# A three-layer interaction network on 8 cores: VectorE's low parts of two units two products later, a direct half and a sum put elsewhere

## The chip, the cores and the metric

The kernel runs on all 8 NeuronCores of one Trainium2 chip as one program. Each core takes 256 of the 2048 batch rows and no core waits for another. The metric is the device time of the slowest core in microseconds (us); the times of several runs and one profiled execution are given.

## The reference, cut to what matters

For each batch row, 39 table rows of 16 numbers are gathered into `x`. Three layers follow. Each forms all products of a field of `x` with a field of `h`, contracts them with weights, and applies a bias and relu. Half of the output of layers 0 and 1 is the next `h`; the other half is "direct", and goes only into the sums over the 16 numbers. A small three-layer tower ends it.

```python
h = x                                   # (B, 39, 16)
for i, S in enumerate([128, 128, 128]):
    Wr = Ws[i].reshape(39, h.shape[1], S)
    out = relu(einsum('bfd,bgd,fgs->bsd', x, h, Wr) + bs[i][None, :, None])
    if i != 2:
        h, direct = out[:, :64], out[:, 64:]
    else:
        direct = out
    outs.append(direct)
z = sum(concatenate(outs, axis=1), axis=-1)          # (B, 256)
h = relu(concatenate([z, dense_ctx], axis=1) @ W_top1 + b_top1)
y = relu(h @ W_top2 + b_top2) @ W_top3
```

## The kernel before

A core works through 9 tiles of batch rows: tile 0 and tile 8 have 16 rows (256 columns, a column being one of the 16 numbers of one row), tiles 1 to 7 have 32 rows (512 columns). Layer 0 uses 7 chunks of products of up to 117 partitions; layers 1 and 2 use 20 chunks of 128.

The chunks of a layer are cut into **units** by a hand-written table (`PLAN`); below, u0, u1, ... are the units of a layer in order. Three kinds exist:

- `full`: VectorE makes the products, TensorE multiplies them in fp32 (two passes per chunk).
- `pool`: VectorE makes the products (z_pool, three buffers); ScalarE rounds them to a high part (z_hi_pool); GpSimd subtracts and leaves the low part (z_lo_pool); TensorE does three cheaper multiplications per chunk (high by high, high by low, low by high).
- `own`: the same, but the products lie in one single PSUM buffer (z_own), and VectorE itself makes the low part (`make_lo`, z_lo_own). The next own product needs the last low part done.

The 10 units of layer 1 are own, pool, pool, own, full, pool, pool, own, full, pool. The 10 of layer 2 are pool, pool, full, pool, own, full, pool, own, full, pool. The order of the contraction on TensorE is that of `contractions`: the high part of each unit in turn, each low part three units behind.

The tile loop of each engine is written out by hand and fixed. In **pass j** every engine does layer 1 of tile j, layer 0 of tile j+1 and layer 2 of tile j. All engines work through their instructions in order and wait on semaphores.

What VectorE does behind a product is set in `products`: the low part of an own unit is "owed" and made behind the next product. Because layer 2's second half needs the second half of `h`, u6 of layer 2 waits for ScalarE's relu steps 4 to 7 of layer 1 (`out1`).

ScalarE, in layer 2, rounds the 8 split units, and behind each rounding it does the steps of `LATE_FINISH`: "h2" steps 4 to 7 are the relus of the second half of layer 1's output (four writes of 32 partitions into `bank`), "h2" 8 is layer 1's direct half, "h1" 0 to 7 are the same relus of layer 0's output for the next tile, "h1" 8 its direct half. "h2" steps 0 to 3 stand ahead of layer 2.

The sums over 16 numbers are VectorE's (`sum_tile`, a TENSOR_REDUCE into `tower`): `sum_layers01(j)` behind layer 2 of tile j, `sum_layer2(j-1)` ahead of layer 2 of tile j. The 64 + 64 partitions that `sum_layers01` reads have two buffers (`direct01[:, j % 2]`).

Of the kernel before, what the change touches and what calls it, by code (L numbers as in the profile page):

```python
# [44 lines left out]
LAST = TILES - 1  # L45
# [13 lines left out]
QUARTERS = P // QUARTER  # L59
# [24 lines left out]
LO_BEHIND = 3  # L84
EARLY_LO = 2

Z_RING = {"pool": 3, "own": 1}
HI_RING = {"pool": 4, "own": 4}
LO_RING = {"pool": 3, "own": 2}
# [3 lines left out]

H1_A, H1_B, X_AGAIN, H2_A, H2_B = range(5)
LATE_FINISH = ((("h2", 4),), (("h2", 5),), (("h2", 6), ("h2", 7)), (("h2", 8), ("h1", 0)),
               (("h1", 1), ("h1", 2)), (("h1", 3), ("h1", 4), ("h1", 5)), (("h1", 6), ("h1", 7), ("h1", 8)))
FINISHES = 2 * QUARTERS + 1


# [21 lines left out]
def kind_of(layer, u):  # L121
    return PLAN[layer][u][1]
# [76 lines left out]
def lo_on_vector(j, layer, u):  # L199

    return kind_of(layer, u) == "own" or (kind_of(layer, u) == "pool" and unit_no(j, layer, u) < EARLY_LO)
# [25 lines left out]
def build(nc, t):  # L227
    with ExitStack() as ctx:
# [275 lines left out]
        @block.vector  # L504
        def _(dve):

            nc.vector.memset(w0_mirror[:, 0, :], 0.0).then_inc(pad_zero, 1)
            dve.wait_ge(w_loaded[0], 16 * 3)

            r = slice(0, PAIR_ROWS)  # L510
            nc.vector.tensor_tensor(w_raw[0][r, :, :], w_raw[0][r, :, :], w0_mirror[r, :, :],
                                    ALU.add).then_inc(w0_added, 1)
            dve.wait_ge(w0_added, 1)

            def weights_lo(layer, first=0, end=None):

                r = slice(0, P if layer else PAIR_ROWS)
                for done, u in enumerate(split_units(layer)):
                    if u < first or (end is not None and u >= end):
                        continue  # L520
                    _, c0, c1 = units(layer)[u]
                    slots = weight_slots(layer, c0, c1)
                    dve.wait_ge(w_hi_made[layer], done + 1)
                    nc.vector.tensor_tensor(w_lo[layer][r, slots, :], w_raw[layer][r, c0:c1, :],
                                            w_hi[layer][r, slots, :].bitcast(F32), ALU.subtract
                                            ).then_inc(w_lo_made[layer], 1)

            weights_lo(0)
            weights_lo(1)
            weights_lo(2, end=len(W2_FIRST_UNITS))  # L530

            def products(j, layer, owed=None):

                r = slice(0, P if layer else PAIR_ROWS)
                p = plan_at(j, layer)
                for u, c0, c1 in units(p):
                    if layer == 0 and c0 == first_pairs(j):
                        dve.wait_ge(pairs_loaded, 16 * PAIR_GROUPS * (j + 1))
                    for part, (first_slot, end) in enumerate(FIRST_WIDE):
                        if j == 0 and layer == 1 and c0 == first_slot:  # L540
                            dve.wait_ge(first_wide_loaded[part], 16 * QUARTERS)
                    if j and layer == 1 and c0 == 0:
                        dve.wait_ge(wide_loaded[j % WIDE_RING], 16 * QUARTERS * ((j + j % 2) // 2))
                    if layer and c0 in (0, X_SLOTS):
                        finished = 2 * QUARTERS if c0 else QUARTERS
                        dve.wait_ge(out0 if layer == 1 else out1, FINISHES * j + finished)
                    n, kind = unit_no(j, layer, u), kind_of(p, u)
                    if layer:
                        fields = wide_of(j, c0 % X_SLOTS, (c1 - 1) % X_SLOTS + 1)
                        which = (H1_A, H1_B)[c0 >= X_SLOTS] if layer == 1 else (H2_A, H2_B)[c0 >= X_SLOTS]  # L550
                        h = h_bank[h_place(j, which)]
                    else:
                        fields = chunks_of(x_pairs, j, c0, c1)
                        h = h_bank[h_place(j - 1, X_AGAIN)]
                    fields = fields.rearrange("p (c n) -> p c n", n=COLS[j])
                    by = h[r, 0:COLS[j]].unsqueeze(1).to_broadcast([r.stop, c1 - c0, COLS[j]])
                    if kind == "full":
                        if n >= FULL_RING:
                            dve.wait_ge(used[kind], n + 1 - FULL_RING)
                        out = z_full[r, n % FULL_RING, 0:c1 - c0, 0:COLS[j]]  # L560
                    else:
                        if n >= Z_RING[kind]:
                            dve.wait_ge(lo_made[kind], n + 1 - Z_RING[kind])
                        out = z_of(kind, n)[r, 0:c1 - c0, 0:COLS[j]]
                    nc.vector.tensor_tensor(out, fields, by, ALU.mult).then_inc(made[kind], 1)  # L565
                    if owed:
                        make_lo(dve, *owed)
                    owed = (j, layer, u) if kind != "full" and lo_on_vector(j, layer, u) else None
                return owed

            def sum_tile(source, k, j):

                nc.vector.tensor_reduce(tower[:, k, FIRST_ROW[j]:FIRST_ROW[j + 1]],
                                        source.rearrange("p (b d) -> p b d", d=DIM), AX.X, ALU.add
                                        ).then_inc(sums[k], 1)

            def sum_layer2(j):
                dve.wait_ge(out2, j + 1)
                sum_tile(direct2[:, 0:COLS[j]], 1, j)

            def sum_layers01(j):
                dve.wait_ge(out0, FINISHES * (j + 1))
                dve.wait_ge(out1, FINISHES * (j + 1))
                sum_tile(direct01[:, j % 2, 0:COLS[j]], 0, j)

            dve.wait_ge(x_again_made, 1)
            dve.wait_ge(first_pairs_loaded, 16 * PAIR_GROUPS)
            products(0, 0)

            for j in range(TILES):  # L590
                if j == 0:
                    wait_weights(dve, [0])
                owed = products(j, 1)
                if j == 0:
                    weights_lo(2, first=len(W2_FIRST_UNITS))
                if j < LAST:
                    dve.wait_ge(first_pairs_loaded, 16 * PAIR_GROUPS * (j + 2))
                    dve.wait_ge(x_again_made, j + 2)
                    owed = products(j + 1, 0, owed)
                if j:  # L600
                    sum_layer2(j - 1)
                if owed:
                    make_lo(dve, *owed)
                owed = products(j, 2)
                if owed:
                    make_lo(dve, *owed)
                sum_layers01(j)
            sum_layer2(LAST)

        @block.tensor  # L610
# [124 lines left out]
        def _(act):  # L735
            def copy_x(j):

                act.wait_ge(base_loaded, 16 * PAIR_GROUPS * (j + 1))
                if j >= 2:
                    wait_z_made(act, j - 2, 2)  # L740
                nc.scalar.activation(h_bank[h_place(j - 1, X_AGAIN)][0:PAIR_ROWS, 0:COLS[j]], x_base[:, 0:COLS[j]], ACT.Copy).then_inc(x_again_made, 1)
# [94 lines left out]
            for j in range(TILES):  # L836
                for i, u in enumerate(split_units(1)):
                    if i == COPY_X_AT and j < LAST:
                        copy_x(j + 1)
                    if i == FINISH2_AT and j:  # L840
                        finish2(j - 1)
                    round_z(j, 1, u)
                    if w2_owed:
                        weight_hi(2, w2_owed.pop(0))
                while w2_owed:
                    weight_hi(2, w2_owed.pop(0))
                if j < LAST:
                    for u in split_units(0):
                        round_z(j + 1, 0, u)
                for step in range(QUARTERS):  # L850
                    finish(j, 1, step)
                for i, u in enumerate(split_units(2)):
                    round_z(j, 2, u)
                    for what, step in LATE_FINISH[i]:
                        if what == "h2":
                            finish(j, 1, step)
                        elif j < LAST:
                            finish(j + 1, 0, step)
                        elif step == 0:
                            top1_relu(0)  # L860
# [61 lines left out]
```

## Time and profile before

| | |
|---|---|
| median of 3 runs | 393.24 us (392.16 to 393.84) |
| the profiled execution | 393.87 us; its slowest core, core 5, spans 392.2 us, and 1.7 us lie around it |
| spans of cores 0 to 4 | 385.0, 384.8, 386.0, 381.8, 385.0 us |
| spans of cores 5 to 7 | 392.2, 390.2, 391.0 us |
| TensorE (PE) busy | 327.6 us, 84% |
| VectorE (DVE) busy | 281.8 us, 72% |
| ScalarE (ACT) busy | 244.8 us, 62% |
| GpSimd (POOL) busy | 259.5 us, 66% |

All rows below are of core 5. Its span has three parts. Up to 116.56 us are the loads, the weights, and passes 0 and 1. From 116.56 to 312.16 us are five equal stretches of 39.12 us, from the end of pass 1 to the end of pass 6. The rest is pass 7, the short pass 8 and the tower. The busy share of TensorE in the middle part is 94%, and the granted clock there is 1.00, which is the 2.4 GHz level.

### The profile page before, as it was taken

What the parts mean: (1) busy time and instruction counts of PE and PEld (TensorE: products, weight loads), DVE (VectorE), ACT (ScalarE), POOL (GpSimd) and SP (SyncE); (2) the same over time, 40 slices, a digit from 0 to 9 for tenths busy, and PEclk for the clock granted to TensorE, in tenths of its full rate; (3) what the DMA queues carried; (4) which work ended last, traced back from release to release, by engine and by line L of the source; (5) the groups of instructions that cost most, each with busy time, mean ns of one, the idle gap of its engine ahead of it and who ended that gap; (6) DMA issues with size and microseconds to landing.
All of it is one profiled execution on the core that took longest, in us unless ns stands there. A gap on an engine that the chain in (4) does not pass through costs nothing.

```text
span 392.2 us, 4946 instructions; the slowest of 8 cores (381.8 to 392.2 us)
## 1 busy us (share of the span) xinstructions
PE 327.6 (84%) x1201; PEld 215.1 (55%) x1201; DVE 281.8 (72%) x299; ACT 244.8 (62%) x368; POOL 259.5 (66%) x181
## 2 busy tenths in 40 slices
PE   0054287988899999999999999999999999799997
PEld 0033274755455655565556555655565556468696
DVE  1411386795888978897889798979897988597420
ACT  0610746862886588658865886588658864875722
POOL 4775076779589888987898878765866476447320
PEclk9985596999999999999999999999999999899998
DMA  7664599499749937937193729362923050000000
GB/s 202 172 108 102 140 169 201 42 244 181 148 110 177 186 86 150 213 48 190 38 211 51 176 57 202 50 178 53 200 43 101 16 119 2 0 0 2 2 0 2
DMA packets 22945, 42.89 MB, mean 109 GB/s; under 512 B 15445, under 2 KB 17710, under 8 KB 20818
## 3 DMA queue, kind: packets, MB, share of 16 engines
q1 hardware_dynamic: 17622, 38.33, 46.2%
q0 software_dynamic: 2560, 0.66, 3.2%
q10 hardware_dynamic: 2735, 3.58, 3.2%
q8 instruction: 11, 0.18, 0.2%
q14 instruction: 17, 0.14, 0.1%
HBM read 41.89 MB, written 0.97 MB: 109 GB/s over the span
## 4 chain that ended last, share of the span: by engine, by line
PE 32%; ACT 24%; issue 16%; DMA 12%; DVE 8%; SPq 6%; POOL 1%; ACTq 0%; DVEq 0%; POOLq 0%
PE bank L651 13%; ACT bank L771 11%; PE bank L640 11%; ACT z_hi_pool L750 7%; PE bank L628 6%; DMA x_rows<-embedding_rows 6%; DVE z_pool L565 5%; DMA x_pairs<-x_rows 4%; ACT z_hi_own L750 3%; SPq L452 2%; ACT direct L761 2%; DMA embedding_rows<-in_tables,table_row 2%; SPq L458 2%; PE bank L687 1%; DVE z_own L565 1%
## 5 line engine op out<-in xcount | busy, mean ns | idle before, releaser
L367 POOL TENSOR_TENSOR z_lo_pool<-z_pool,z_hi_pool 128x1024 fp32r<-128x1024 f32 (+4 forms) x96 | 182.0, 1902 | 84.6 <-ACT z_hi_pool L750 72.0
L651 PE MATMUL bank<-z_full,w_full 128*128 128x512 f32 (+6 forms) x318 | 133.7, 557 | 0.0
L750 ACT ACTIVATE z_hi_pool<-z_pool 128x1024 fp32r<-128x1024 f32 (+4 forms) x98 | 83.5, 861 | 75.1 <-DVE z_pool L565 72.6
L771 ACT ACTIVATE bank<-bank,b 32x512 f32<-32x512 f32 (+1 forms) x144 | 86.1, 598 | 35.5 <-remote 19.4
L565 DVE TENSOR_TENSOR z_pool<-x_wide,bank 128x1024 f32<-128x1024 f32 (+2 forms) x90 | 84.2, 952 | 19.3 <-ACT bank L771 19.3
L404 POOL DMA_INDIRECT embedding_rows<-in_tables,table_row x80 | 76.9, 961 | 29.8 <-DVE z_lo_pool L367 14.1
L651 PEld LDWEIGHTS bank<-z_full,w_full 128*128 128x128 f32 (+3 forms) x318 | 60.5, 193 | 46.2 <-issue 41.4
L640 PE MATMUL bank<-z_hi_pool,w_hi 128*128 128x512 f32 (+5 forms) x169 | 72.7, 434 | 15.0 <-ACT z_hi_pool L750 14.0
L565 DVE TENSOR_TENSOR z_full<-x_wide,bank 128x1536 f32<-128x1536 f32 (+5 forms) x45 | 70.6, 1569 | 3.0 <-PE bank L651 3.0
L367 DVE TENSOR_TENSOR z_lo_own<-z_own,z_hi_own 128x1024 fp32r<-128x1024 f32 (+4 forms) x53 | 50.3, 949 | 30.1 <-ACT z_hi_own L750 29.7
L640 PE MATMUL bank<-z_hi_pool,w_lo 128*128 128x512 f32 (+5 forms) x169 | 62.7, 375 | 0.0
L628 PE MATMUL bank<-z_lo_pool,w_hi 128*128 128x512 f32 (+5 forms) x169 | 60.5, 426 | 1.0 <-POOL z_lo_pool L367 1.0
L640 PE MATMUL bank<-z_hi_own,w_hi 128*128 128x512 f32 (+3 forms) x88 | 35.2, 403 | 20.8 <-ACT z_hi_own L750 20.8
L640 PEld LDWEIGHTS bank<-z_hi_pool,w_hi 128*128 128x128 f32 (+2 forms) x169 | 32.5, 192 | 35.4 <-issue 31.3
L750 ACT ACTIVATE z_hi_own<-z_own 128x1024 fp32r<-128x1024 f32 (+4 forms) x53 | 42.6, 804 | 8.4 <-DVE z_own L565 6.9
L565 DVE TENSOR_TENSOR z_own<-x_wide,bank 128x1024 f32<-128x1024 f32 (+2 forms) x45 | 41.1, 913 | 9.3 <-ACT bank L771 9.3
L628 PEld LDWEIGHTS bank<-z_lo_pool,w_hi 128*128 128x128 f32 (+2 forms) x169 | 31.3, 189 | 15.6 <-issue 11.4
L640 PEld LDWEIGHTS bank<-z_hi_pool,w_lo 128*128 128x128 f32 (+2 forms) x169 | 32.8, 194 | 7.9 <-issue 3.8
L640 PEld LDWEIGHTS bank<-z_hi_own,w_hi 128*128 128x128 f32 (+1 forms) x88 | 17.1, 194 | 32.2 <-issue 30.1
L640 PE MATMUL bank<-z_hi_own,w_lo 128*128 128x512 f32 (+3 forms) x88 | 33.1, 379 | 0.0
L628 PE MATMUL bank<-z_lo_own,w_hi 128*128 128x512 f32 (+3 forms) x88 | 26.8, 370 | 0.0
L565 DVE TENSOR_TENSOR z_full<-x_pairs,bank 117x1536 f32<-117x1536 f32 (+2 forms) x11 | 15.5, 1408 | 11.6 <-DMA x_pairs<-x_rows 9.7
(38 smaller groups left out, 158.5 us busy)
## 6 DMA issues: line engine op xcount, KB each, us to landing
x_wide<-x_rows SPq DMA_DIRECT2D x28, 640.0 KB
x_pairs<-x_rows SPq DMA_DIRECT2D x21, 390.0 KB
x_pairs<-x_rows SPq DMA_DIRECT2D x21, 156.0 KB
top<-in_W ACTq DMA_DIRECT2D x2, 1280.0 KB
x_base<-x_rows SPq DMA_DIRECT2D x21, 78.0 KB
embedding_rows<-in_tables,table_row POOLq DMA_INDIRECT x80
x_wide<-x_rows SPq DMA_DIRECT2D x4, 320.0 KB
x_pairs<-x_rows SPq DMA_DIRECT2D x6, 195.0 KB
```

The lines of the kernel that those rows point to most:

```text
L367: eng.tensor_tensor(lo[r], z_of(kind, n)[r, m, cols], hi[r].bitcast(F32), ALU.subtract).then_inc(lo_made[kind], 1)
L404: pool.indirect_dma_start(out=rows[:, j % AHEAD, g * DIM:(g + 1) * DIM], out_offset=None, in_=t["tables"], in_offset=bass.IndirectOffsetOn ...
L452: sp.dma_start(chunks_of(x_pairs, j, c0, c1)[g * FIELDS:(g + 1) * FIELDS], window(j, shift(0, g), [[COLS[j], FIELDS]], c0, c1)).then_inc(d ...
L458: sp.dma_start(wide_of(j, t0, t1)[q * QUARTER:(q + 1) * QUARTER], window(j, q * X_SLOTS, [[0, QUARTER]], t0, t1)).then_inc(done, 16)
L565: nc.vector.tensor_tensor(out, fields, by, ALU.mult).then_inc(made[kind], 1)
L628: ins = nc.tensor.matmul(acc[:, cols], w_of[r, w, :], z[r, c - c0, :], start=False, stop=(final and c == c1 - 1))
L640: nc.tensor.matmul(acc[:, cols], part[layer][r, w, :], z_hi[kind][r, n % HI_RING[kind], c - c0, cols], start=(c == 0 and part is w_hi), st ...
L651: ins = nc.tensor.matmul(acc[:, cols], w_of, z_full[r, n % FULL_RING, c - c0, cols], start=(c == 0), stop=(final and c == c1 - 1))
L687: ins = nc.tensor.matmul(top2_bank[m][:, cols], wt2[:, k, m * P:(m + 1) * P], act1[:, k, cols], start=(k == 0), stop=(k == steps - 1))
L750: nc.scalar.activation(z_hi[kind][r, n % HI_RING[kind], m, 0:COLS[j]], z_of(kind, n)[r, m, 0:COLS[j]], ACT.Copy).then_inc(hi_made[kind], 1)
L761: nc.scalar.activation(direct01[half, j % 2, cols], acc[HALF:P, cols], ACT.Relu, bias=bias[HALF:P, :]).then_inc(done, 1)
L771: nc.scalar.activation(h[q * QUARTER:(q + 1) * QUARTER, cols], acc[src, cols], ACT.Relu, bias=bias[src, :]).then_inc(done, 1)
```

## The change

The edits, in the order in which they stand in the diff:

1. `LO_TWO_LATER` names u0 of layer 1 and u4 of layer 2, both own units. `products` makes their low part behind the second product that follows them, and no longer behind the first.
2. `LATE_FINISH` loses its last step, ("h1", 8). The direct half of layer 0 of tile j is done in layer 1 of pass j, behind the rounding of u0. So it stands behind one rounding that it stood ahead of.
3. `sum_layers01(j-1)` moves from the end of pass j-1 to pass j, behind `sum_layer2(j-1)` and ahead of layer 2.
4. The last tile's `sum_layers01` stays where it was.

```diff
+LO_TWO_LATER = ((1, 0), (2, 4))
+
...
-               (("h1", 1), ("h1", 2)), (("h1", 3), ("h1", 4), ("h1", 5)), (("h1", 6), ("h1", 7), ("h1", 8)))
+               (("h1", 1), ("h1", 2)), (("h1", 3), ("h1", 4), ("h1", 5)), (("h1", 6), ("h1", 7)))
+DIRECT0_AT = 1
...
                     nc.vector.tensor_tensor(out, fields, by, ALU.mult).then_inc(made[kind], 1)
-                    if owed:
+                    if owed and (owed[1] != layer or owed[1:] not in LO_TWO_LATER or u >= owed[2] + 2):
                         make_lo(dve, *owed)
-                    owed = (j, layer, u) if kind != "full" and lo_on_vector(j, layer, u) else None
+                        owed = None
+                    if kind != "full" and lo_on_vector(j, layer, u):
+                        if owed:
+                            make_lo(dve, *owed)
+                        owed = (j, layer, u)
...
                 if j:
                     sum_layer2(j - 1)
+                    sum_layers01(j - 1)
                 if owed:
                     make_lo(dve, *owed)
                 owed = products(j, 2)
                 if owed:
                     make_lo(dve, *owed)
-                sum_layers01(j)
+            sum_layers01(LAST)
             sum_layer2(LAST)
...
                     if i == COPY_X_AT and j < LAST:
                         copy_x(j + 1)
+                    if i == DIRECT0_AT and j:
+                        finish(j, 0, 2 * QUARTERS)
```

The instructions of TensorE, GpSimd and SyncE stand as before. On VectorE, from u5 of layer 2 of tile 2 to the first units of layer 1 of tile 3 (a line number is 3 higher after the change up to the products, 7 or 8 higher behind them), there stood:

```order
L565 TENSOR_TENSOR z_full<-x_wide,bank 128x1536
L367 TENSOR_TENSOR z_lo_own<-z_own,z_hi_own 128x512
L565 TENSOR_TENSOR z_pool<-x_wide,bank 128x1024
L565 TENSOR_TENSOR z_own<-x_wide,bank 128x1024
L565 TENSOR_TENSOR z_full<-x_wide,bank 128x2048
L367 TENSOR_TENSOR z_lo_own<-z_own,z_hi_own 128x1024
L565 TENSOR_TENSOR z_pool<-x_wide,bank 128x1024
L573 TENSOR_REDUCE tower<-direct 128x32
L565 TENSOR_TENSOR z_own<-x_wide,bank 128x512
L565 TENSOR_TENSOR z_pool<-x_wide,bank 128x1024
L367 TENSOR_TENSOR z_lo_own<-z_own,z_hi_own 128x512
L565 TENSOR_TENSOR z_pool<-x_wide,bank 128x1024
```

and now stand:

```order
L568 TENSOR_TENSOR z_full<-x_wide,bank 128x1536
L568 TENSOR_TENSOR z_pool<-x_wide,bank 128x1024
L370 TENSOR_TENSOR z_lo_own<-z_own,z_hi_own 128x512
L568 TENSOR_TENSOR z_own<-x_wide,bank 128x1024
L568 TENSOR_TENSOR z_full<-x_wide,bank 128x2048
L370 TENSOR_TENSOR z_lo_own<-z_own,z_hi_own 128x1024
L568 TENSOR_TENSOR z_pool<-x_wide,bank 128x1024
L568 TENSOR_TENSOR z_own<-x_wide,bank 128x512
L568 TENSOR_TENSOR z_pool<-x_wide,bank 128x1024 x2
L370 TENSOR_TENSOR z_lo_own<-z_own,z_hi_own 128x512
L568 TENSOR_TENSOR z_own<-x_wide,bank 128x1024
```

The low part of u4 (128x512, the first L367) now comes behind the product of u6, the reduction is gone from between the layers, and layer 1's first low part comes behind the products of both u1 and u2.

Still on VectorE, between layer 0 of the next tile and layer 2, there stood:

```order
L565 TENSOR_TENSOR z_own<-x_pairs,bank 117x1024
L565 TENSOR_TENSOR z_full<-x_pairs,bank 117x1536
L367 TENSOR_TENSOR z_lo_own<-z_own,z_hi_own 117x1024
L573 TENSOR_REDUCE tower<-direct 128x32
L565 TENSOR_TENSOR z_pool<-x_wide,bank 128x512
```

and now stand:

```order
L568 TENSOR_TENSOR z_own<-x_pairs,bank 117x1024
L568 TENSOR_TENSOR z_full<-x_pairs,bank 117x1536
L370 TENSOR_TENSOR z_lo_own<-z_own,z_hi_own 117x1024
L580 TENSOR_REDUCE tower<-direct 128x32 x2
L568 TENSOR_TENSOR z_pool<-x_wide,bank 128x512
```

The reduction of `direct01` has come in here, behind that of layer 2 (both read a tile named direct...).

On ScalarE, at the end of layer 2 and the start of the next layer 1, there stood:

```order
L750 ACTIVATE z_hi_pool<-z_pool 128x1024
L771 ACTIVATE bank<-bank,b 32x512 x2
L761 ACTIVATE direct<-bank,b 64x512
L750 ACTIVATE z_hi_own<-z_own 128x512
L750 ACTIVATE z_hi_pool<-z_pool 128x1024 x2
```

and now stand:

```order
L758 ACTIVATE z_hi_pool<-z_pool 128x1024
L779 ACTIVATE bank<-bank,b 32x512 x2
L758 ACTIVATE z_hi_own<-z_own 128x512
L769 ACTIVATE direct<-bank,b 64x512
L758 ACTIVATE z_hi_pool<-z_pool 128x1024 x2
```

The direct half (64x512) and the rounding of u0 of layer 1 have changed places.

## Rows read from the trace of the kernel before

In the rows in order of time the columns are the start (us from the start of the span), the time from start to end (us), the engine, the line, the operation, out<-in by name, the shapes and the count, and in brackets how long the engine sat idle before it and who ended that. PE is TensorE, DVE is VectorE, ACT is ScalarE, POOL is GpSimd.

**Rows 1.** Busy time of each engine in two stretches (us, busy us, clock, DMA).

```profile
116.56:312.16 195.60, 183.83 (x616) 113.29 (x615) 169.06 (x156) 141.38 (x185) 149.39 (x91) 1.00 0.59 122
...
340.00:344.00 4.00, 4.00 (x10) 2.45 (x10) 2.70 (x3) 3.87 (x6) 4.00 (x2) 0.59 0.00 0
```

**Rows 2.** The chain that ended last, passes 4 and 5 (start us, us, what).

```profile
233.91 0.68 DVE tower L573
...
241.22 2.27 PE bank L640 x8
```

**Rows 3.** VectorE in order of time, passes 4 and 5.

```profile
226.16 0.69 DVE L367 TENSOR_TENSOR z_lo_own<-z_own,z_hi_own 128x512 fp32r<-128x512 f32 x1 [1.31 <-ACT z_hi_own L750]
226.77 1.21 DVE L565 TENSOR_TENSOR z_pool<-x_wide,bank 128x1024 f32<-128x1024 f32 x1
...
231.64 1.23 DVE L367 TENSOR_TENSOR z_lo_own<-z_own,z_hi_own 128x1024 fp32r<-128x1024 f32 x1 [0.33 <-ACT z_hi_own L750]
232.78 1.21 DVE L565 TENSOR_TENSOR z_pool<-x_wide,bank 128x1024 f32<-128x1024 f32 x1
...
238.66 1.21 DVE L565 TENSOR_TENSOR z_pool<-x_wide,bank 128x1024 f32<-128x1024 f32 x1
...
258.17 1.82 DVE L565 TENSOR_TENSOR z_pool<-x_wide,bank 128x512 f32<-128x512 f32 x2 [1.93 <-ACT bank L771]
```

**Rows 4.** ScalarE in order of time, same stretch.

```profile
225.39 0.60 ACT L750 ACTIVATE z_hi_own<-z_own 128x512 fp32r<-128x512 f32 x1
...
226.73 0.64 ACT L771 ACTIVATE bank<-bank,b 32x512 f32<-32x512 f32 x1
228.13 1.06 ACT L750 ACTIVATE z_hi_pool<-z_pool 128x1024 fp32r<-128x1024 f32 x1 [0.76 <-DVE z_pool L565]
...
231.49 1.99 ACT L771 ACTIVATE bank<-bank,b 32x512 f32<-32x512 f32 x3
234.14 1.06 ACT L750 ACTIVATE z_hi_pool<-z_pool 128x1024 fp32r<-128x1024 f32 x1 [0.66 <-DVE z_pool L565]
...
237.91 1.06 ACT L750 ACTIVATE z_hi_pool<-z_pool 128x1024 fp32r<-128x1024 f32 x1
240.02 1.06 ACT L750 ACTIVATE z_hi_pool<-z_pool 128x1024 fp32r<-128x1024 f32 x1 [1.05 <-DVE z_pool L565]
241.16 1.03 ACT L750 ACTIVATE z_hi_own<-z_own 128x1024 fp32r<-128x1024 f32 x1
```

**Rows 5.** TensorE in order of time, same stretch.

```profile
226.13 0.47 PE L640 MATMUL bank<-z_hi_own,w_hi 128*128 128x512 f32 x1 [0.54 <-ACT z_hi_own L750]
...
231.61 0.47 PE L640 MATMUL bank<-z_hi_own,w_hi 128*128 128x512 f32 x1 [0.36 <-ACT z_hi_own L750]
...
232.85 3.59 PE L651 MATMUL bank<-z_full,w_full 128*128 128x512 f32 x8
...
238.59 0.40 PE L640 MATMUL bank<-z_hi_own,w_hi 128*128 128x512 f32 x1
...
241.22 0.47 PE L640 MATMUL bank<-z_hi_pool,w_hi 128*128 128x512 f32 x1 [0.95 <-ACT z_hi_pool L750]
...
242.33 0.47 PE L640 MATMUL bank<-z_hi_own,w_hi 128*128 128x512 f32 x1
...
243.33 0.39 PE L628 MATMUL bank<-z_lo_own,w_hi 128*128 128x512 f32 x1
```

**Rows 6.** TensorE in layer 2 of pass 7, where it waits for nothing.

```profile
344.43 0.40 PE L640 MATMUL bank<-z_hi_own,w_hi 128*128 128x512 f32 x1
...
349.30 0.39 PE L640 MATMUL bank<-z_hi_own,w_hi 128*128 128x512 f32 x1
...
350.43 1.88 PE L651 MATMUL bank<-z_full,w_full 128*128 128x512 f32 x4
```

**Rows 7.** GpSimd in order of time, layer 2 of pass 4.

```profile
230.17 2.42 POOL L367 TENSOR_TENSOR z_lo_pool<-z_pool,z_hi_pool 128x1024 fp32r<-128x1024 f32 x1
```

**Rows 8.** VectorE in pass 1, at layer 0 of tile 2.

```profile
96.58 1.23 DVE L565 TENSOR_TENSOR z_own<-x_pairs,bank 117x1024 f32<-117x1024 f32 x1 [4.22 <-DMA x_pairs<-x_rows]
```

## The prediction, made before the changed kernel ran

> **What bounds the kernel now.** I read the busy times first. The middle of the span is five equal passes: 195.6 us for five, so 39.12 us each, and TensorE is busy for 183.83 of them, 94%, at a granted clock of 1.00 [rows 1]. TensorE is the bound, but 2.36 us of each pass it is idle. The chain of waits says where: at the hand-over from layer 2 to the next layer 1 it leaves TensorE and runs over VectorE and ScalarE. It passes through the reduction at 233.91, which nobody there needs, and comes back to TensorE at 241.22 [rows 2]. So I read that hand-over engine by engine, in order of time.
>
> TensorE waits four times in a pass. Two waits (before u1 and before u4 of layer 2, the last 0.54 us [rows 5]) hang on relus of layer 1, which the change leaves alone. The other two are 0.36 us before u7 of layer 2 (231.61) and 0.95 us before u2 of layer 1 (241.22) [rows 5]. Those the change reaches.
>
> **The low part of u4, two products later.** Before, VectorE waits for the rounding of u4, makes its low part at 226.16 and only then the product of u6 at 226.77 [rows 3]. ScalarE is through with the direct half and one relu (226.73 + 0.64, and 0.03 to the next) at 227.40, then idles 0.76 us until 228.13 [rows 4]. All that u6's product needs is the relu that ends where the rounding of u4 begins, 225.39. One hand-over costs about 0.15 us (226.77 + 1.21 = 227.98, ScalarE starts at 228.13). So the product runs from 225.53 to 226.74, and ScalarE takes it at 227.40: **0.73 us earlier**. VectorE's low part of u4 follows at 226.66 and u7's product at 227.27 (1.13 and 0.61 behind). Both are early enough: ScalarE comes to u7 behind u6's rounding and two relus, at 229.8, and TensorE takes u4's low part only behind u7.
>
> TensorE then no longer waits before u7. How long the same stretch takes without a wait stands in pass 7: 4.87 us from the start of u4 to that of u7 and 1.13 us for the five matmuls up to the full u8, 0.226 each [rows 6]. In the middle passes the two are 5.48 and 1.24 [rows 5]. Four matmuls behind a wait take 1.00 (242.33 to 243.33), not 0.90, so a wait costs 0.10 on top of its idle time. u4 still waits, so u7 starts at 226.13 + 4.87 + 0.10 = 231.10; its rounding, used at once at 231.61 before, is now usable 0.73 earlier, at 230.88. The full u8 starts at 232.23, **0.62 us earlier**, and layer 1's u0 at 238.59 - 0.62 = 237.97.
>
> **The direct half, the reduction and the low part of u0.** The rounding of u9 hangs on the low part of u7 at 231.64 and the product at 232.78 [rows 3]; these move by 0.73, so ScalarE starts it at 233.41. ScalarE has been free since 232.8. The same six operations follow, in another order, so u1 is rounded at 237.91 - 0.73 = 237.18; u0 is now ahead of the direct half: u9's 1.08 and two relus of 0.67 later, from 235.83 to 236.45.
>
> The reduction at 233.91 takes 0.60 us of VectorE; without it, and with the low part of u0 postponed, the products of layer 1 follow each other: u0 at 233.18, u1 at 233.78, u2 at 234.91, ended at 236.12. Before, u2's product started at 238.66, and ScalarE idled 1.05 us for it until 240.02. Now ScalarE rounds u2 directly behind u1, at 238.26, done at 239.32. VectorE makes u0's low part at 236.61 and u3's own product at 237.23, done at 238.45; ScalarE rounds that from 239.34 to 240.37.
>
> On TensorE, u1 of layer 1 starts at 238.42 (its rounding is done at 238.24, plus 0.14: just in time), and would be through at 239.32. u2 is usable at 239.46: start there, four matmuls in 1.00. u3 is usable at 240.51, 1.00 more: the low part of u0 starts at **241.51, where it started at 243.33** [rows 5]. The gain of a hand-over is **1.82 us**. From there to the end of layer 1 TensorE waited for nothing; VectorE and ScalarE are about 2.0 us earlier there (u5's product needs u3's low part, which came with u3's rounding at 241.16, now at 239.34), more than TensorE's 1.82, so no new wait.
>
> **Where the moved reduction goes.** It lands where VectorE sits idle for 1.93 us, ahead of u0 of layer 2 at 258.17 [rows 3]. VectorE arrives there some 2.0 us earlier and the relus 1.8, so about 1.5 us of cover is left behind its 0.60: nothing. Without cover it would cost 0.60 a pass, 3.6 in all.
>
> **GpSimd** keeps its order. Layer 1's u2 product needs a z_pool buffer, freed by the low part of u6, which ends at 230.17 + 2.42 = 232.59 [rows 7], 2.3 us before 234.91. SyncE and its transfers keep their order too; what they bring is wanted up to 2 us earlier in pass 2 and 11 us in pass 7.
>
> **The sum.** The hand-over with full tiles on both sides occurs at the ends of passes 1 to 6: 6 x 1.82 = **10.9 us**. I count none at the end of pass 0: VectorE waits 4.22 us in pass 1 for x_pairs, until 96.58 [rows 8], and swallows what was won before. None in pass 7, where TensorE runs without a wait from u4 on [rows 6], nor in the short pass 8. There the reduction of tile 7 now stands later, between layer 1 of tile 8 and the tower's first matmuls; I count nothing for it, and at most its 0.60 us once. The profiled execution goes from 393.87 to 383.0; it stands 0.63 above the median, so the median goes from 393.24 to **382.3**.
>
> The bounds of a hand-over are its plain idle time, 0.36 + 0.95 = 1.31 (7.9 us in all, 385.4), and what TensorE would gain if ScalarE were never late there: fourteen plain matmuls of 0.226 behind 237.97 end at 241.13, 2.20 before 243.33 (13.2 in all, 380.0). I take 1.82, since ScalarE's row is written out step by step and ends between the two.
>
> The Trainium skill (Perfetto Trace Analysis, Tensor Engine Instruction) says that a matmul's end in the profile is estimated and only its start is observed. The trace agrees: matmuls 0.40 us long start 0.226 apart. Going by ends and the idle time between them the sum would be 7.9; by starts it is 10.9.
>
> **Rivals.**
>
> *Only the visible idle time comes back* (the restart cost stays, or ScalarE is late by a few tenths at u2 and u3): 7.9 us, 385.3. For it: u1, u7 and u2 are met with margins of 0.04, 0.2 and below zero. Against it: pass 7 shows the pace without waits [rows 6].
>
> *One of the two waits stays*, by a late buffer or transfer. If layer 1's u2 is still late, a hand-over gives the 0.62 of u7 alone, 3.7 us, 389.5. For it: GpSimd and the transfers have less room in every pass. Against it: the 2.3 us of GpSimd [rows 7].
>
> *The transfers bound the passes.* The wait of 4.22 us in pass 1 [rows 8] comes again in later passes, since they are asked for earlier. All gain is given back: 393. Against it: in the five middle passes VectorE waits for none, and the transfer engines are busy 0.59 of the time [rows 1].
>
> *Slower: TensorE's clock.* A TensorE at 97% instead of 94% could be granted less. In pass 7 there is a stretch of 4 us at 0.59, which loses 4 x 0.41 = 1.6 us [rows 1]. The point from which this decides is 22 us at the lower level, 1.2 GHz, half of which eats the 10.9. With 6.5 us of each of six passes there, the loss is 19.5 and the time 402. Against it: 195.6 us at 1.00 [rows 1].
>
> The Trainium skill (TensorE: Matmul & The Clock Gate, the part on the clock gate) says that a current limit lowers the clock of a die once several of its cores run dense matmuls. Here all eight ran them, at 1.00: the trace disagrees, and I leave it a small chance.
>
> **How the numbers follow.** Forecast 0.57; visible idle only 0.19; one wait stays 0.12; transfers 0.08; clock 0.04. The range must reach to the visible-idle case with the spread of the start-up (the three runs differ by 1.7 us): 379.8 to 387.0 holds 0.8. A measurement of this kernel tells about 0.5%, 2 us, from no change. Faster: the first three, 0.88; same: 0.08; slower: 0.04.
>
> **What would show each step.** In the changed profile, the product of u6 stands ahead of u4's low part and ScalarE has no idle time before u6's rounding. TensorE's wait before u7 of layer 2 is gone, and its 0.95 before u2 of layer 1 is 0.15 or less. The passes take 37.3 us instead of 39.12. VectorE idles about 1.5 us ahead of layer 2, and no reduction is on the chain. The prediction is wrong if a new wait of TensorE appears in layer 1, if passes of 37.8 us or more are seen, or if the clock in them is below 1.00.

## The result, and the profile of the changed kernel

The changed kernel takes **382.2 us** (median of 7 runs, 380.32 to 382.8) and the kernel before 395.38 us in the runs beside it (392.16 to 395.94). The ratio is **0.967, 95% interval 0.963 to 0.972**. Forecast were 382.3 us, in a range of 379.8 to 387.0. That the two times lie 0.1 us apart is partly luck: the forecast started from 393.24, the median of three runs, and took 10.9 us off; the passes gave 11.8, and the medians differ by 13.2. Ratios leave out executions in which one die was slower than the other (in the longest of the changed kernel, run again below, 418.54 us, cores 0 to 3 showed a granted clock of 0.79 to 0.83 and the other four 0.96), while medians hold all executions.

The profiled execution took 380.32 us. Its slowest core is core 3 with a span of 378.8; the others span 372.7 to 377.2. All rows below are of core 3 unless said otherwise. TensorE is now busy for 324.8 us (86%), VectorE 284.1 (75%), ScalarE 243.7 (64%), GpSimd 259.8 (69%).

To measure a pass I take one event that comes once in each: the start of the four relus with which ScalarE ends layer 1. In order of time (start us, us, engine, line, what), the first and the last of seven on ScalarE:

```profile
95.55 2.64 ACT L779 ACTIVATE bank<-bank,b 32x512 f32<-32x512 f32 x4
...
319.42 2.65 ACT L779 ACTIVATE bank<-bank,b 32x512 f32<-32x512 f32 x4 [3.00 <-PE bank L636]
```

Six passes lie between them, 223.87 us. Three stretches of the same core (us, length, busy us of PE, PEld, DVE, ACT and POOL, granted clock, DMA share, GB/s): the first of the six, one in the middle, and what follows the last.

```profile
95.55:133.76 38.21, 37.96 (x121) 24.26 (x122) 36.36 (x35) 28.13 (x39) 30.62 (x20) 0.91 0.81 153
...
208.00:245.17 37.17, 36.16 (x125) 22.77 (x124) 33.87 (x32) 28.15 (x38) 31.40 (x20) 1.00 0.62 129
...
319.42:378.80 59.38, 53.32 (x263) 41.03 (x261) 30.31 (x41) 33.05 (x64) 21.81 (x15) 0.91 0.00 1
```

The reader is to see three things. A middle pass takes 37.15 us (37.12 to 37.22 on all cores), where it took 39.12 [rows 1]: **1.97 us gained** (core by core 1.88 to 1.98, since the other cores took 39.07 to 39.12 before). TensorE is busy for 97% of it, at a granted clock of 1.00, the 2.4 GHz level. And the first pass of this core is 1.06 us longer at a mean granted clock of 0.91; core 0 has 37.11 there at 1.00. Such a dip is not new: see the clock rival below.

The 13.55 us between the two profiled executions (393.87 and 380.32) divide as follows. The six passes give 10.85 (234.72 before on core 5, 223.87 now; 11.8 on cores without the dip of the clock). Core 3 reaches the first mark 3.32 us sooner than core 5 did, which is start-up: on core 3 itself that mark stood at 88.42 before. The last part is 0.77 longer (58.61 and 59.38), and 0.15 less lies around the span. So the change is worth 6 x 1.97 = 11.8 us, and the interval of the ratio (11 to 14.5 us) holds that.

The chain that ended last, by engine, on the page:

```profile
PE 57%; ACT 12%; DMA 12%; issue 8%; SPq 7%; DVE 2%; POOL 1%; ACTq 0%; DVEq 0%; POOLq 0%
```

Before it had 32% on TensorE, 24% on ScalarE and 8% on VectorE. No reduction stands on it any more.

Now the hand-over, against [rows 3 to 5]. The rounding of u4 began at 225.39 and begins here at 217.20, so 8.19 us are to be taken off the prediction's times. VectorE:

```profile
210.86 1.82 DVE L568 TENSOR_TENSOR z_pool<-x_wide,bank 128x512 f32<-128x512 f32 x2 [1.54 <-ACT bank L779]
...
217.34 1.22 DVE L568 TENSOR_TENSOR z_pool<-x_wide,bank 128x1024 f32<-128x1024 f32 x1 [0.68 <-POOL z_lo_pool L370]
218.48 0.68 DVE L370 TENSOR_TENSOR z_lo_own<-z_own,z_hi_own 128x512 fp32r<-128x512 f32 x1
...
225.58 2.35 DVE L568 TENSOR_TENSOR z_pool<-x_wide,bank 128x1024 f32<-128x1024 f32 x2
228.78 0.69 DVE L370 TENSOR_TENSOR z_lo_own<-z_own,z_hi_own 128x512 fp32r<-128x512 f32 x1 [0.85 <-ACT z_hi_own L758]
```

ScalarE:

```profile
217.20 0.60 ACT L758 ACTIVATE z_hi_own<-z_own 128x512 fp32r<-128x512 f32 x1
...
218.53 0.64 ACT L779 ACTIVATE bank<-bank,b 32x512 f32<-32x512 f32 x1
219.19 1.06 ACT L758 ACTIVATE z_hi_pool<-z_pool 128x1024 fp32r<-128x1024 f32 x1
...
225.21 1.06 ACT L758 ACTIVATE z_hi_pool<-z_pool 128x1024 fp32r<-128x1024 f32 x1 [0.66 <-issue]
...
228.97 2.01 ACT L758 ACTIVATE z_hi_pool<-z_pool 128x1024 fp32r<-128x1024 f32 x2
231.00 1.03 ACT L758 ACTIVATE z_hi_own<-z_own 128x1024 fp32r<-128x1024 f32 x1
```

TensorE:

```profile
214.22 0.47 PE L648 MATMUL bank<-z_hi_pool,w_hi 128*128 128x512 f32 x1 [0.48 <-ACT z_hi_pool L758]
...
217.94 0.47 PE L648 MATMUL bank<-z_hi_own,w_hi 128*128 128x512 f32 x1 [0.54 <-ACT z_hi_own L758]
...
222.90 0.39 PE L648 MATMUL bank<-z_hi_own,w_hi 128*128 128x512 f32 x1
...
231.18 0.42 PE L648 MATMUL bank<-z_hi_pool,w_hi 128*128 128x512 f32 x1
...
232.18 0.47 PE L648 MATMUL bank<-z_hi_own,w_hi 128*128 128x512 f32 x1
...
233.19 0.39 PE L636 MATMUL bank<-z_lo_own,w_hi 128*128 128x512 f32 x1
```

The product of u6 (217.34) stands ahead of the low part of u4 (218.48), and ScalarE goes from the relu at 218.53 to u6's rounding at 219.19 without idle time. TensorE reaches u7 (222.90) without a wait, and u2 of layer 1 (231.18) too. Two waits are left, 0.48 and 0.54 us, both in layer 2, which the change does not reach. One name is to be read with care: the wait ahead of 217.34 is put down to GpSimd. In four other passes of this same core the wait is as long (0.67 or 0.68 us) and the profile names ScalarE's relu. Here that relu ends at 217.17 (two relus of 1.32 from 215.85), 0.17 ahead of the product, while GpSimd's low part runs until 217.35 (2.41 from 214.94), past the product's start. So the relu is the releaser here as well.

### The profile page after: what moved, and what is told of

Same layout as the page of the kernel before. It is cut to its first block, busy times and chain, and to the rows that moved or that the text cites. A ratio compares the mean times of both kernels' runs of the same rounds, so it can differ in the third digit from the quotient of the medians.

```text
span 378.8 us, 4946 instructions; the slowest of 8 cores (372.7 to 378.8 us)
## 1 busy us (share of the span) xinstructions
PE 324.8 (86%) x1201; PEld 217.1 (57%) x1201; DVE 284.1 (75%) x299; ACT 243.7 (64%) x368; POOL 259.8 (69%) x181
## 4 chain that ended last, share of the span: by engine, by line
PE 57%; ACT 12%; DMA 12%; issue 8%; SPq 7%; DVE 2%; POOL 1%; ACTq 0%; DVEq 0%; POOLq 0%
PE bank L659 24%; PE bank L648 20%; PE bank L636 11%; ACT bank L779 8%; DMA x_rows<-embedding_rows 6%; DMA x_pairs<-x_rows 4%; ACT z_hi_pool L758 3%; SPq L455 3%; SPq L461 2%; DMA embedding_rows<-in_tables,table_row 2%; PE bank L695 1%; DVE z_pool L568 1%; ACT z_hi_own L758 1%; PE bank L682 1%; SPq L449 1%
## 5 line engine op out<-in xcount | busy, mean ns | idle before, releaser
L758 ACT ACTIVATE z_hi_pool<-z_pool 128x1024 fp32r<-128x1024 f32 (+4 forms) x98 | 82.6, 859 | 59.6 <-DVE z_pool L568 55.2
L568 DVE TENSOR_TENSOR z_own<-x_wide,bank 128x1024 f32<-128x1024 f32 (+2 forms) x45 | 41.3, 917 | 11.8 <-ACT bank L779 10.0
```

Of the source, the lines that this page charges most:

```text
L758: nc.scalar.activation(z_hi[kind][r, n % HI_RING[kind], m, 0:COLS[j]], z_of(kind, n)[r, m, 0:COLS[j]], ACT.Copy).then_inc(hi_made[kind], 1)
```

## The experiments

Theory A is the prediction's account: a piece of the change is worth what it takes from TensorE's waits by the steps above, and work under other cover is worth nothing. Theory B is in each run the rival that its expectation names. The judged number is the length of a middle pass, the same on all cores within 0.1 us (leaving out the first of the six and the odd long pass of the last section). Where no core is named, rows are of core 3. Where a run is shown once, its total time is within the spread of the start-up, and only the pass is used.

| kernel | edit | middle pass, us | A | B | time, us |
|---|---|---|---|---|---|
| before | | 39.12 | | | 395.38 |
| changed | | 37.15 | 37.3 | | 382.2 |
| reduction_alone | the sums only | 39.09 | 39.12 | 38.5 | 396.09, once |
| u4_alone | u4's low part only | 38.36 | 38.4 | 38.5 | 389.79, two runs |
| u0_alone | u0's low part only | 38.16 | 38.2 | 37.8 or less | 389.08, once |
| lo_alone | both low parts | 37.42 | 37.4 | 38.4 | 386.11 |
| moves_alone | direct half and sums | 38.38 | 38.3 | 37.8 | 392.69 |
| all_but_direct | changed, direct half back | 37.42 | 37.42 | 37.15 | 386.71, once |
| all_but_reduction | changed, sums back | 37.15 | 37.15 | 37.8 | 385.1, once |
| two_more_sums | changed, 1.2 us more in the cover | 37.13 | 37.15 | 38.35 | 386.03, once |
| four_more_sums | changed, 2.4 us more in the cover | 37.88 | 38.0 | 39.55 | 386.8, once |
| u4_rounded_early | changed, u4 rounded sooner | 36.46 | 36.3 | 37.0 to 37.2 | 378.68 |

**The two low parts without the rest** (lo_alone), against the kernel before:

```diff
+LO_TWO_LATER = ((1, 0), (2, 4))
...
-                    if owed:
+                    if owed and (owed[1] != layer or owed[1:] not in LO_TWO_LATER or u >= owed[2] + 2):
```

> Only the two low parts come two products later; the direct half and the reduction stay where they were before the change. A middle pass took 39.12 us before and 37.15 us after the whole change. Theory A (what is worth something is only what the products of u6 of layer 2 and u2 of layer 1 wait for): the reduction left in place costs nothing, since the product of u2 still ends 1.4 us before ScalarE comes to it; the direct half left in place makes the rounding of u0, its low part and so u3's product 0.33 us too late for ScalarE: 37.4 us a pass, 10.3 us less than before in the six passes. Theory B (each thing taken off the chain is worth its own duration): the reduction (0.60) and the direct half (0.69) come back: 38.4 us a pass.

Measured: 386.11 us (385.33 to 387.84) beside 395.32, ratio 0.973 (0.965 to 0.980), passes of 37.42. That is 1.70 of the 1.97. TensorE has one wait left at the hand-over, before u3 of layer 1:

```profile
234.78 0.47 PE L646 MATMUL bank<-z_hi_own,w_hi 128*128 128x512 f32 x1 [0.17 <-ACT z_hi_own L756]
```

**The sums alone** (reduction_alone), against the kernel before:

```diff
                     sum_layer2(j - 1)
+                    sum_layers01(j - 1)
...
-                sum_layers01(j)
+            sum_layers01(LAST)
```

> Only sum_layers01 moves ahead of layer 2. Theory A: u0's product of layer 1 starts 0.60 us earlier and then waits in ScalarE's queue, VectorE's low part of u0 still comes at the end of u0's rounding: a middle pass stays at 39.12 us, the chain merely runs over something else. Theory B: the reduction stands on the chain with 0.68 us in each pass, so a pass takes 38.5 us.

Measured: 39.09 us, so at most 0.03 a pass against core 5; the seven other cores of the kernel before show 39.07 to 39.12 themselves, so no gain is seen at all. Yet the reduction stood on the chain of waits before [rows 2]. VectorE shows why it is worth nothing. First the kernel before (core 5), then this one (core 5): the low part of u0 of layer 1.

```profile
238.05 0.69 DVE L367 TENSOR_TENSOR z_lo_own<-z_own,z_hi_own 128x512 fp32r<-128x512 f32 x1 [1.74 <-ACT z_hi_own L750]
```

```profile
233.52 0.69 DVE L367 TENSOR_TENSOR z_lo_own<-z_own,z_hi_own 128x512 fp32r<-128x512 f32 x1 [2.33 <-ACT z_hi_own L751]
```

The 0.60 us taken away ahead of it come back as a wait for ScalarE, 1.74 to 2.33. Here ScalarE comes to u0's rounding behind u9, two relus and the direct half, and VectorE's two products were ready long before. TensorE's waits are those of before, 0.36 and 0.95 us.

**The direct half and the sums, without the low parts** (moves_alone), against the kernel before:

```diff
-               (("h1", 1), ("h1", 2)), (("h1", 3), ("h1", 4), ("h1", 5)), (("h1", 6), ("h1", 7), ("h1", 8)))
+               (("h1", 1), ("h1", 2)), (("h1", 3), ("h1", 4), ("h1", 5)), (("h1", 6), ("h1", 7)))
+DIRECT0_AT = 1
```

> The direct half and the reduction move, the low parts stay one product behind. Theory A: u0 of layer 1 is rounded 0.71 us earlier, so its low part and the product of u2 are, TensorE's wait before u2 falls from 0.95 to about 0.2 and the one before u7 of layer 2 (0.36) stays: 38.3 us a pass, 4.7 us less in six. Theory B: 0.60 and 0.69 off the chain, 37.8 us a pass.

Measured: 392.69 us (388.64 to 420.59, six runs; with so wide a spread the time says little) and passes of 38.38: 0.74 gained. The wait before u7 of layer 2 is the 0.36 of before, and that before u2 of layer 1 has shrunk:

```profile
235.93 0.47 PE L642 MATMUL bank<-z_hi_pool,w_hi 128*128 128x512 f32 x1 [0.23 <-ACT z_hi_pool L752]
```

Of its 0.95 us, 0.72 are gone. The direct half takes 0.68 with 0.03 to the next, so u0's rounding comes 0.71 sooner, and with it the low part and the product of u2 behind it.

**Each low part by itself** (u4_alone, u0_alone). In the first the table holds u4 only, in the second u0 only; nothing else is changed from the kernel before.

```diff
+LO_TWO_LATER = ((2, 4),)
```

```diff
+LO_TWO_LATER = ((1, 0),)
```

> Only the low part of u4 of layer 2 comes two products later. Theory A: ScalarE loses its 0.76 us of idle time before u6, everything behind it moves by 0.73, TensorE's wait before u7 of layer 2 goes, the one before u2 of layer 1 stays at about 0.9: 38.4 us a pass. Theory B: the 0.60 us of the low part: 38.5 us a pass; A and B do not differ here, the run gives the share of u4.

> Only the low part of u0 of layer 1 comes two products later. Theory A: ScalarE's wait of 1.05 us before u2 of layer 1 goes and TensorE's of 0.95 with it; u3 is now late by some 0.3; the wait before u7 of layer 2 stays: 38.2 us a pass. With u4 alone (38.36) the sum of the two gains would then be 1.7, as the two together (37.42). Theory B: the waits overlap, and u0 alone gives 1.3 or more (37.8 or less).

Measured: 38.36 and 38.16 us, gains of 0.75 and 0.95. They sum to 1.70, what both gave together. The first row is TensorE in u4_alone, the second in u0_alone (core 5 both):

```profile
228.89 0.47 PE L646 MATMUL bank<-z_hi_pool,w_hi 128*128 128x512 f32 x1 [0.95 <-ACT z_hi_pool L756]
```

```profile
219.69 0.47 PE L646 MATMUL bank<-z_hi_own,w_hi 128*128 128x512 f32 x1 [0.36 <-ACT z_hi_own L756]
```

Each edit took its own wait and left the other at its full length. In u0_alone a smaller wait has come in, 0.15 to 0.18 us before u3 of layer 1 (some 0.3 were expected), the one that lo_alone has too; so the 0.95 gained is what is left of a larger gain, and that it equals the idle time of 0.95 is chance.

**The changed kernel without one of its parts** (all_but_direct, all_but_reduction):

```diff
-DIRECT0_AT = 1
...
-                    if i == DIRECT0_AT and j:
-                        finish(j, 0, 2 * QUARTERS)
```

```diff
-                    sum_layers01(j - 1)
...
-            sum_layers01(LAST)
+                sum_layers01(j)
```

> The changed kernel with the direct half of layer 0 back where it was. The two low parts alone took 37.42 us a pass, the whole change 37.15. Theory A: the 0.27 us are the direct half's, so 37.42 again. Theory B: they are the reduction's, so 37.15.

> The changed kernel with the sums of the direct halves put back at the end of layer 2; the other moves stay. Theory A (the sums are worth nothing once the low parts are later, as they were worth nothing alone): the pass stays 37.15 us. Theory B (they stood on the chain, and become visible only when the low parts no longer cover them): 37.15 + 0.6 to 0.7 = 37.8 us.

Measured: 37.42 us without the direct half's move, and 37.15 without that of the sums. So the sums are worth nothing in company too, and the direct half is worth 0.27, where it was worth 0.74 (together with the sums, which alone are worth nothing) while the low parts stood as before. The 0.27 are the wait before u3 of layer 1 that lo_alone shows. There u3 starts 0.57 us behind the matmul ahead of it (234.21 and 234.78), in the changed kernel 0.28 (231.90 and 232.18), where the pace without a wait is 0.23. In all_but_reduction VectorE idles 2.14 us ahead of layer 2 (core 5) instead of 1.54:

```profile
210.88 1.82 DVE L568 TENSOR_TENSOR z_pool<-x_wide,bank 128x512 f32<-128x512 f32 x2 [2.14 <-ACT bank L778]
```

**How much the new place of the sums can hold** (two_more_sums, four_more_sums). The changed kernel makes two or four additional sums of the same direct half, into a tile that nothing reads; no result changes.

```diff
+                for k in range(4 if 0 < j < LAST else 0):
+                    nc.vector.tensor_reduce(spare_sum[:, k, 0:TILE_ROWS[j]],
+                                            direct01[:, j % 2, 0:COLS[j]].rearrange("p (b d) -> p b d", d=DIM), AX.X, ALU.add)
```

> The changed kernel with two additional TENSOR_REDUCEs of the same operands for each middle unit pair's direct half, written into a scratch tile that nothing reads, directly behind the real ones ahead of layer 2: 2 x 0.60 = 1.20 us more of VectorE in each pass, at the new place of the sums. Theory A (at that place VectorE waits 1.54 us for ScalarE's bank, and what it does there is hidden up to that): the pass stays 37.15 us. Theory B (VectorE's work is on the path wherever it stands): 37.15 + 1.20 = 38.35 us.

> As the run with two, with four: 2.40 us more of VectorE in each pass. Theory A: 1.54 of it fits into the wait, 0.86 does not, so the pass is 37.15 + 0.86 = 38.0 us (37.9 to 38.1), less if TensorE's own slack behind it absorbs some. Theory B: 37.15 + 2.40 = 39.55 us.

Measured: 37.13 and 37.88 us. VectorE ahead of layer 2, with two:

```profile
204.91 1.26 DVE L593 TENSOR_REDUCE spare_sum<-direct 128x32 f32<-128x512 f32 x2
206.10 0.67 DVE L581 TENSOR_REDUCE tower<-direct 128x32 f32<-128x512 f32 x1
207.14 1.82 DVE L569 TENSOR_TENSOR z_pool<-x_wide,bank 128x512 f32<-128x512 f32 x2 [0.37 <-ACT bank L783]
```

and with four:

```profile
204.09 2.45 DVE L593 TENSOR_REDUCE spare_sum<-direct 128x32 f32<-128x512 f32 x4
206.46 0.67 DVE L581 TENSOR_REDUCE tower<-direct 128x32 f32<-128x512 f32 x1
207.06 1.80 DVE L569 TENSOR_TENSOR z_pool<-x_wide,bank 128x512 f32<-128x512 f32 x2
```

Two of them leave 0.37 of the 1.54 us. With four the wait is gone, the product starts 3.57 us behind the pass's mark (203.49) instead of 2.83, 0.74 later, and the pass is 0.73 longer. The first of the six passes shows it too: no additional sum stands in it, and it takes 37.12 to 37.31 on the eight cores. The cover was 2.37 - 0.74 = 1.63 us, 0.09 more than the idle time that the profile shows.

**A version with one more wait taken away** (u4_rounded_early). TensorE's 0.54 us before u4 of layer 2 are left. Here u4 is rounded directly behind u3 and the relus (steps 6 and 7) come after it. u4's low part is not postponed. The direct half of layer 0 goes behind the rounding of u3 of layer 1:

```diff
-LO_TWO_LATER = ((1, 0), (2, 4))
+LO_TWO_LATER = ((1, 0),)
...
-LATE_FINISH = ((("h2", 4),), (("h2", 5),), (("h2", 6), ("h2", 7)), (("h2", 8), ("h1", 0)),
-               (("h1", 1), ("h1", 2)), (("h1", 3), ("h1", 4), ("h1", 5)), (("h1", 6), ("h1", 7)))
-DIRECT0_AT = 1
+LATE_FINISH = ((("h2", 4),), (("h2", 5),), (), (("h2", 6), ("h2", 7), ("h2", 8), ("h1", 0)),
+               (), (("h1", 1), ("h1", 2), ("h1", 3), ("h1", 4), ("h1", 5)), (("h1", 6), ("h1", 7)))
+DIRECT0_AT = 4
```

> The changed kernel with ScalarE's order in layer 2 changed once more: u4 is rounded straight behind u3, ahead of the relu steps 6 and 7, its low part comes one product later again, steps 1 and 2 of the next layer 0 output stand behind the rounding of u7, and the direct half of layer 0 four roundings later. Theory A: TensorE's wait of 0.54 us before u4 goes, u6's product and rounding come 0.13 later, all roundings up to u3 of the next layer 1 are usable before TensorE comes to them: 0.8 us less a pass, 36.3 us, about 377.5 us in all. Theory B (ScalarE is itself the bound of this stretch, so that what is won at u4 is lost at u7 or at u2 and u3 of layer 1): 37.0 to 37.2 us a pass, 382.

> The changed kernel once more, on the chip on which the others of this call run. 37.15 us a pass, 382 us; against the kernel before 0.967 as measured, or 0.97 to 0.973 (11.8 us of 395) if the six passes are all of the gain and the first measurement had a lucky start-up. With u4_rounded_early beside it, it gives their difference.

Measured: **378.68 us** (377.26 to 381.58, 6 runs), ratio 0.962 (0.955 to 0.969) to the kernel before, which took 394.84 there. The changed kernel ran again beside it: 383.48 us, ratio 0.970 (0.963 to 0.976), passes of 37.15. So this version beats both in its median, though the two intervals overlap; its passes are 36.46 against 37.15. TensorE in the same stretch, u1 and u4 of layer 2:

```profile
213.55 0.47 PE L648 MATMUL bank<-z_hi_pool,w_hi 128*128 128x512 f32 x1 [0.48 <-ACT z_hi_pool L758]
...
216.57 0.39 PE L648 MATMUL bank<-z_hi_own,w_hi 128*128 128x512 f32 x1
```

In the five middle passes only the wait before u1 is left. The gain is 0.69 a pass, 0.11 short of the 0.8 expected. From start to start there was more to win than the idle time of 0.54: in the changed kernel u4 starts 0.94 us behind the matmul ahead of it (217.00 and 217.94) and the next one 0.30 behind u4, where 0.23 is the pace, 0.78 in all. Where the other 0.09 went is not worked out.

## Why the prediction came out as it did

**The bound and the place: right.** Passes shrank by what TensorE stopped waiting, counted from start to start. u4_alone took the 0.36 before u7 and left the 0.95 before u2; u0_alone the other way round.

**The low part of u4: right.** u6's product was forecast at 225.53 - 8.19 = 217.34 and starts at 217.34; its rounding at 219.21, and starts at 219.19; u7 at 222.91, and starts at 222.90. u0 of layer 1 was forecast at 229.78 and starts there, 0.62 earlier. Only the rival that leaves the wait before u2 of layer 1 was priced too low, at 0.62 a hand-over: u4_alone, which is that case, gives 0.75. There u2 starts 24.25 us behind the pass's mark (228.89 less 204.64) and before 25.01 (241.22 less 216.21), 0.76 sooner, since what it waits for comes by ScalarE, and ScalarE is the 0.73 ahead.

**The direct half and the low part of u0: the mechanism right, one size off.** u9's rounding was forecast at 225.22 (225.21). Then comes the one term that was mis-sized: I gave each rounding of 1024 elements 1.08 us from start to start. The two of u1 and u2, back to back, take 2.01 from 228.97 to 230.98, 0.95 for the first. u3's rounding thus starts at 231.00, forecast at 231.15. TensorE starts u2 at 231.18 (forecast 231.27), u3 at 232.18 (232.32) and the low part of u0 at 233.19 (233.32). At that low part, which stood at 243.33 - 8.19 = 235.14, the hand-over gives 1.95 us, by the length of a pass **1.97, where the prediction had 1.82**, and the six give 11.8 where it had 10.9. One premise was read inconsistently: the prediction has VectorE and ScalarE "about 2.0" earlier behind u3, but its own two times for u3's rounding (241.16 and 239.34) differ by 1.82, no more than TensorE's gain. Measured they are 1.97 (ScalarE, 232.97 to 231.00) and 2.02 (VectorE's low part of u3, 234.40 to 232.38), so no new wait came.

**The cost of a wait: counted rightly in the sum, put too low in words.** The prediction says that a wait costs 0.10 on top of its idle time. The two waits showed 1.31 us of idle time and the gain is 1.97, so that can't be all. These rows of the kernel before (core 5) stand around u2 of layer 1, at 241.22:

```profile
239.88 0.40 PE L640 MATMUL bank<-z_hi_pool,w_lo 128*128 128x512 f32 x1
...
241.53 0.40 PE L640 MATMUL bank<-z_hi_pool,w_lo 128*128 128x512 f32 x1
```

A matmul that doesn't wait starts 0.23 us behind the one ahead of it, though each is shown 0.40 long. u2 starts 1.34 behind, so 1.11 late, where the idle time shown is 0.95; the next starts 0.31 behind, another 0.08. The wait cost 1.19, and by the prediction's own 5.48 and 4.87 the one before u7 cost 0.61 for 0.36 shown: about 0.25 on top of each. The two are 1.80 together. The rest is in small delays ahead of u1 and u3 that show no idle time (u3 starts 0.33 behind the matmul ahead of it before, and 0.28 now). The sum was spared, since it went by starts. The Trainium skill (Perfetto Trace Analysis, Tensor Engine Instruction) has a matmul's end as an estimate and its start as what the profiler reports; the rows agree, with 0.40 shown and 0.23 apart.

**The moved reduction: right, and worth less than it looked.** The prediction let its removal shorten VectorE's row of products and charged nothing at its new place. The new place is free: 1.54 us of wait were left there, forecast at about 1.5. The removal gave nothing either, alone or in company. The prediction never priced that by itself, and its first paragraph, which calls the sum something that nobody there needs and finds it on the chain, invites a reader to think it worth 0.6 us. Alone it is hidden by the wait for ScalarE. In company its absence lets VectorE reach u0's low part sooner and then wait for ScalarE, 0.48 to 0.49 us in the other middle passes and 0.85 in the one shown (228.78); with the sum put back that wait is gone (all_but_reduction), and the 0.1 us that it does not hold is not felt by TensorE.

**The rivals.** "Only the visible idle time" would have given passes of 37.81; they are 37.15. "One wait stays" falls with the rows of TensorE. "The transfers bound the passes" falls with 1.00 clock and 97% busy in a middle pass, at a DMA share of 0.62. The clock rival in its strong form, 6.5 us at the lower level in every pass, did not come. But the first of the six passes has a dip on half of the cores (0.91, 0.95, 0.92 and 0.94 on cores 3, 5, 6 and 7), and it had one before as well (0.96, 0.93, 0.96 and 0.96 on cores 0, 2, 6 and 7). The prediction had named a clock below 1.00 in the passes as a sign of being wrong, and its sum counts nothing for a dip of one pass; it had read the clock of core 5 alone. What is new is not the dip but its price. This is core 2 of the kernel before, in its first pass:

```profile
92.30:131.38 39.08, 37.88 (x121) 23.71 (x122) 35.02 (x33) 28.24 (x39) 29.84 (x20) 0.93 0.73 152
```

TensorE is busy there for 37.88 us instead of 36.76 in a later pass, and the pass is no longer than the others: the slower clock filled idle time. The changed kernel has less idle time to fill, and its dips cost 1.06, 0.61 and 0.14 us on cores 3, 6 and 7, and nothing on core 5. The Trainium skill (TensorE: Matmul & The Clock Gate, the clock gate) lets a current limit lower a die's clock under dense matmuls of several cores; the middle passes of this trace disagree, with 1.00 on all eight cores and TensorE 97% busy on core 3, while the execution of 418.54 us, with 0.79 to 0.83 on the four cores of one die, fits such a limit. What decides between the two is not shown.

**The ends.** Counted at nothing were pass 0, pass 7, the short pass and the tower. The last part of the span is 0.77 us longer on the slowest core, within the 58.6 to 61.8 us that it takes on the cores of either kernel. The sum of tile 7 costs nothing there: it ends at 348.12 (two sums from 346.85), VectorE then waits 4.65 us for ScalarE, and the tower's first matmul that needs it starts at 351.23, without a gap behind the ones ahead of it.

## What to carry to other kernels

An instruction that stands on the chain of waits is worth what remains when it is gone: ask what the next instruction on its engine waits for otherwise, and how long. Here 0.60 us on the chain of every pass were worth 0.03 us at most, while two low parts put behind one more product each, with no work saved, were worth 1.70. Write out the row of the in-order engine that releases the bound engine, step by step, with one operation at a time in its new place; and take gains from start to start, not from idle time: 1.31 us of idle time shown gave back 1.97. What two edits are worth apart does not tell what they are worth together unless they end different waits: the low parts added up (0.75 and 0.95), the direct half went from 0.74 to 0.27.

## What the runs showed of the hardware that I had not expected

- ScalarE's roundings of 128x1024 that directly follow each other take 0.95 us from start to start (2.01 for two), though one alone shows 1.06.
- In four of the kernels one pass is 0.34 to 0.38 us longer than the others, the same pass on every core: 36.80 for 36.46 in u4_rounded_early, 37.8 for 37.42 in all_but_direct, 37.49 for 37.13 in two_more_sums, 38.23 for 37.88 in four_more_sums. In the last VectorE stands idle with nothing named that it waits for:

```profile
219.26 1.23 DVE L371 TENSOR_TENSOR z_lo_own<-z_own,z_hi_own 128x1024 fp32r<-128x1024 f32 x1 [0.39 <-issue]
```

  In the changed kernel VectorE also starts the low part of u0 of layer 1 0.36 us later in one pass (228.78, a wait of 0.85 where the others have 0.49), but TensorE does not feel it. In all_but_direct and u4_rounded_early it is the same instruction in the same pass; in two_more_sums and four_more_sums it is another one. The cause is not shown.
- What a dip of the granted clock costs depends on how much idle time TensorE has: a mean of 0.91 in the first of the six passes cost nothing in moves_alone (core 4: 38.35 us, where the others take 38.38) and 1.06 us in the changed kernel (core 3: 38.21 for 37.15). So part of what a tighter schedule wins can go again, here 1.06 of 11.8 us on the slowest core. Why the dips stand in the first of the six passes is not shown.
